# Starting the pair stage token tile by token tile behind the projection, without a barrier, and the ffn in the same way

### Which function is being tuned?

```python
catq = _div_clamp_fp8(cat, proj_smooth)                     # cat: 512 tokens x 4096
x2 = x + einsum('bsi,oi->bso', catq, wproj) * (proj_in_scale * proj_w_scale)
x = layernorm(x2)                                           # xln
xn = (x - mu) * rsqrt(var + LN_EPS) * gamma + beta          # y, turned: yT
h = einsum('bsd,fd->bsf', xn, W1)                           # 128 hidden
pair = relu(h[:, :, None, :] - h[:, None, :, :] + b1)       # 64 x 64 pairs a batch
pair = relu(einsum('bijf,gf->bijg', pair, W2) + b2)
sim = einsum('bijg,og->bijo', pair, W3)[..., 0] + b3[0]
_, top_idx = top_k(sim.at[:, diag, diag].set(0.0), 6)       # mask: 6 of 64
q, k, v = split(einsum('bsd,ed->bse', xn, Wqkv) + bqkv)     # 32 heads of 2
ao = softmax(q k / sqrt(2) + mask) v
x3 = x + (xln + ao Wout + bout)
out = x3 + gelu(layernorm(x3) w1 + b1) w2 + b2              # w1, w2 ternary, 2048 hidden
```

### Which lines change?

Projection: four slots for the head tiles instead of two and three for the split weights instead of two; the loads of heads 2 and 3 are issued ahead of the last store of heads; the loads for the tail are issued behind all loads of the projection. The semaphores of `attend` are cleared by GpSimd behind the third product. The residual and norms move into `sparse_attention`, with no barrier between; rows are turned and hidden rows computed by token tile, the fourth tile inside the pair loop. Half of the products for q, k and v are issued inside the pair loop. The bias and residual add goes from GpSimd to VectorE. Strided reductions over six ranks become adds and maxima of halves. Output products, x3, its norm, the turn and the split for the ffn go by token tile, the high part being cast straight from PSUM, and the barrier ahead of the ffn is gone.

```diff
 # attend, gpsimd
-            tail.norm1.gpsimd(0) ...
-            G.wait_ge(proj.acc_done, 4)
-            G.wait_ge(tail.d_in, 16 * 7)
-            G.wait_ge(proj.high_done, 8)
+            G.wait_ge(proj.part_done, 3)
+            G.wait_ge(proj.high_done, 3)
+            G.wait_ge(proj.low_done, 3)
+            G.wait_ge(proj.cat_in[0], 16 * 2)
             core.clear_stage()
 # attend, sync
-                if n == N - 1:
-                    proj.load_weights(2)
...
+                if n == N - 2:
+                    proj.load_weights(2)
+            SP.wait_ge(u_done, NG * N)
+            proj.load_heads(2)
             proj.load_weights(3)
+            proj.load_heads(3)
             store_outputs(N // 2 - 1)
-            proj.load_heads(2)
-            proj.load_heads(3)
-            SP.wait_ge(o_moved, N)
-            tail.load()
             for k in range(4, 8):
                 proj.load_weights(k)
                 proj.load_heads(k)
+            tail.load()
 # Projection
-        after(SP, self.part_done, k - 1)
+        after(SP, self.part_done, k - 3)          # load_heads: catq[k % 4]
-        after(A, self.part_done, k - 1)
+        after(A, self.part_done, k - 2)           # high: w_hi[k % 3]
 # sparse_attention, tensor
-            PE.wait_ge(tail.norm2.out_done, 4)
-            feat.tensor(1, y, banks)
-            ...
+            for t in range(3):
+                turn_rows(t)
+                hidden(t)
             for item in range(32):
                 ...
+                if item == 1:
+                    turn_rows(3)
+                if item == 3:
+                    hidden(3)
+                if 8 <= item < 24 and item % 2 == 0:
+                    token_rows((item - 8) // 8, (item - 8) // 2 % 4)
             last_layer(7)
+            for t in range(2, 4):
                 for c in range(4):
+                    token_rows(t, c)
             ...
             for t in range(4):
-                mm = PE.matmul(s_ps[:, t, :], aoT[:, t * P:(t + 1) * P], wout[:], start=True, stop=True)
-            mm.then_inc(out_done, 1)
+                PE.wait_ge(ao_moved, t // 2 + 1)
+                PE.matmul(s_ps[:, t, :], aoT[:, t * P:(t + 1) * P], wout[:], start=True, stop=True).then_inc(out_done, 1)
 # sparse_attention, vector
-            V.wait_ge(h_moved, 2)
-            for unit in range(AHEAD):
-                first_layer(unit)
+            tail.residual(0)
+            for t in range(3):
+                tail.middle(t)
+                tail.residual(t + 1)
+                tail.end(t)
+            first_layer(0)
+            first_layer(1)
+            tail.middle(3)
+            first_layer(2)
+            tail.end(3)
             ...
-            V.tensor_reduce(mx[:], sc[:].rearrange("p t x -> p x t"), AX.X, ALU.max).then_inc(s_step, 1)
+            V.tensor_tensor(half[:, :, 0:P], sc[:, 0:3, :], sc[:, 3:6, :], ALU.max).then_inc(s_step, 1)
             ...
-            V.tensor_tensor(x3[:], s_ps[:], xln[:], ALU.add).then_inc(x3_done, 1)
+            def residual(t):
+                V.wait_ge(out_done, t + 1)
+                V.tensor_tensor(x3[:, t, :], s_ps[:, t, :], xln[:, t, :], ALU.add).then_inc(x3_done, 1)
+                V.wait_ge(x3_done, t + 1)
+                norm3.vector_stats(t, x3)
+            residual(0)
+            for t in range(4):
+                if t < 3:
+                    residual(t + 1)
+                norm3.vector_apply(t, x3, xn)
 # ternary_ffn
-            feat.tensor(2, xn, banks)
+            for t in range(4):
+                PE.wait_ge(norm3.out_done, t + 1)
+                after(PE, x_split, t - 1)
+                for c in range(4):
+                    mm = PE.transpose(banks[t % 2][:, c * P:(c + 1) * P], xn[:, t, c * P:(c + 1) * P], core.ident[:])
+                mm.then_inc(x_turned, 1)
 # ... ScalarE casts x_hi from the bank, VectorE subtracts it for x_lo, tile by tile
 # build
         attend(core, tail)
-        nc.all_engine_barrier()
         ...
-        sparse_attention(core, tail, x3, w1, w1_in)
-        nc.all_engine_barrier()
-        ternary_ffn(core, x3, w1, w1_in)
+        sparse_attention(core, tail, x3, xn, norm3, w1, w1_in)
+        ternary_ffn(core, x3, xn, norm3, w1, w1_in)
```

More of the change, by code:

```diff
@@ L380, in attend @@
             norm.place(inner, "a")
+        proj = Projection(core, tail.acc_done)
+        with ExitStack() as late:
+            core.sb(late, "tail_room", [P, 1024])
+            proj.place_more(late)
         x.place_values(stack)
@@ L1057, in vector @@
                 proj.low(k)
[L1058 to L1066, removed]
+            V.tensor_tensor(tail.psc[:], core.row("proj_in_scale"), core.row("proj_w_scale"), ALU.mult).then_inc(tail.x2_done, 1)
+            V.wait_ge(tail.x2_done, 1)
         def scalar():
@@ L1657, in load, with residual, middle, end @@
         self.c.load_late_rows()
+    def residual(self, t):
+        V = self.c.DVE
+        V.wait_ge(self.acc_done, t + 1)
+        V.scalar_tensor_tensor(self.x2[:, t, :], self.sums[t], self.psc[:, 0:1], self.x_sb[:, t, :], ALU.mult,
+                               ALU.add).then_inc(self.x2_done, 1)
+        V.wait_ge(self.x2_done, t + 2)
+        self.norm1.vector_stats(t, self.x2)
+    def middle(self, t):
+        self.norm1.vector_apply(t, self.x2, self.xln)
+        self.c.DVE.wait_ge(self.norm1.out_done, t + 1)
+        self.norm2.vector_stats(t, self.xln)
+    def end(self, t):
+        self.norm2.vector_apply(t, self.xln, self.y)
 class Projection:
     ORDER = (0, 1, 4, 5, 2, 6, 3, 7)
-    def __init__(self, core, o_stored):
-        self.c, self.o_stored = core, o_stored
+    def __init__(self, core, acc_done):
+        self.c, self.acc_done = core, acc_done
         sem = core.sem
-        self.cat_in, self.w_in = [sem("cat_in0"), sem("cat_in1")], [sem("wp_in0"), sem("wp_in1")]
+        self.o_stored = sem("o_stored")
+        self.cat_in, self.w_in = [sem(f"cat_in{i}") for i in range(4)], [sem("wp_in0"), sem("wp_in1")]
         self.high_done, self.low_done = sem("wp_high"), sem("wp_low")
-        self.part_done, self.acc_done = sem("proj_part"), sem("proj_acc")
-    def place(self, stack):
[L1676 to L1680, removed]
+        self.part_done = sem("proj_part")
+    def place_more(self, stack):
+        sb = self.c.sb
+        self.catq = [None, None] + [sb(stack, f"catq{i}", [P, 4, 512], F32R) for i in (2, 3)]
+        self.w_hi = [None, None, sb(stack, "wp_hi2", [P, 4, 512], F32R)]
+        self.w_lo = [None, None, sb(stack, "wp_lo2", [P, 4, 512], F32R)]
+    def place(self, stack):
+        sb = self.c.sb
+        self.w_raw = sb(stack, "wp_raw", [P, 2, 4, 512])
+        for i in range(2):
+            self.catq[i] = sb(stack, f"catq{i}", [P, 4, 512], F32R)
+            self.w_hi[i] = sb(stack, f"wp_hi{i}", [P, 4, 512], F32R)
+            self.w_lo[i] = sb(stack, f"wp_lo{i}", [P, 4, 512], F32R)
     def load_weights(self, k):
@@ L1769, in tensor, with turn_rows, hidden @@
         def tensor():
-            PE.wait_ge(tail.norm2.out_done, 4)
-            feat.tensor(1, y, banks)
[L1772 to L1776, removed]
+            def turn_rows(t):
+                PE.wait_ge(tail.norm2.out_done, t + 1)
+                after(PE, y_moved, t)
+                for c in range(4):
+                    mm = PE.transpose(s_ps[:, 2, c * P:(c + 1) * P], y[:, t, c * P:(c + 1) * P], ident[:])
+                mm.then_inc(y_turned, 1)
+            def hidden(t):
+                if t == 0:
+                    PE.wait_ge(d_in, 16 * 7)
+                PE.wait_ge(y_moved, t + 1)
+                after(PE, h_moved, 2 * (t - 1))
+                cols = slice(t * P, (t + 1) * P)
+                for c in range(4):
+                    mm = PE.matmul(s_ps[:, t % 2, cols], wh[:, c, :], yT[:, c, cols], start=(c == 0), stop=(c == 3))
+                mm.then_inc(h_done, 1)
+            for t in range(3):
+                turn_rows(t)
+                hidden(t)
             def last_layer(group):
@@ L1786, in last_layer, with token_rows @@
                 mm.then_inc(sim_done, 1)
+            def token_rows(t, c):
+                out = s_ps[:, 3 - t // 2, 192 * (t % 2):192 * (t % 2) + 192]
+                PE.matmul(out, yT[:, c, t * P:(t + 1) * P], wqkv[:, c, :], start=(c == 0), stop=False)
+                if c == 3:
+                    if t == 0:
+                        PE.wait_ge(zeroed, 4)
+                    mm = PE.matmul(out, one_row[0:1, :], bqkv[0:1, :], start=False, stop=True)
+                    if t % 2:
+                        mm.then_inc(qkv_done, 1)
             for item in range(32):
@@ L1856, in vector @@
                     first_layer(item // 2 + AHEAD)
+            V.tensor_tensor(xln[:], xln[:], x2[:], ALU.add).then_inc(res_done, 1)
+            V.wait_ge(core.late_in, 16)
+            V.wait_ge(res_done, 1)
+            V.tensor_tensor(xln[:], xln[:], core.row("bout").unsqueeze(1).broadcast_to([P, 4, 512]),
```

(106 more changed lines are left out.)

125 lines of the change are left out of this document (51 added, 74 removed).

### What does the profiler show before the change?

One profiled execution on the slowest core, in us unless ns is written; L12 is line 12 of the kernel. 1 busy time (PEld: TensorE's weight loads), 2 busy tenths in 40 slices (PEclk: granted clock), 3 DMA queues, 4 the chain that ended last, 5 costly groups with the idle time before them and its releaser, 6 DMA issues. The chain is left out here.

```text
span 2039.7 us, 30835 instructions
## 1 busy us (share of the span) xinstructions
PE 1889.2 (93%) x10105; PEld 1602.7 (79%) x10105; DVE 1119.1 (55%) x2977; ACT 953.9 (47%) x1938; POOL 632.1 (31%) x735
## 2 busy tenths in 40 slices
PE   3999999899999999999999999999999999884859
PEld 3778888788888888888888888888888887761337
DVE  6565465545564556455645565656565644435743
ACT  4554444545554555444545454545454544314611
POOL 3234553322232223333333343333333323002010
PEclk8999999999999999999999999999999999997969
DMA  6675444443544445344534453545444534452020
GB/s 196 205 248 169 120 134 152 136 132 111 173 155 127 122 158 174 98 128 152 174 109 145 139 170 109 151 139 164 114 147 140 149 111 135 133 196 83 3 83 21
DMA packets 225824, 280.66 MB, mean 138 GB/s; under 512 B 60346, under 2 KB 131259, under 8 KB 225667
## 3 DMA queue, kind: packets, MB, share of 16 engines
q1 hardware_dynamic: 215170, 277.84, 43.6%
q10 hardware_dynamic: 8448, 0.43, 0.2%
q0 software_dynamic: 2048, 0.43, 0.1%
HBM read 238.85 MB, written 39.22 MB: 136 GB/s over the span
## 5 line engine op out<-in xcount | busy, mean ns | idle before, releaser
L505 PE MATMUL kx_ps<-ctxT_hi,wk_hi 128*128 128x400 f32 (+1 forms) x1024 | 365.5, 357 | 16.2 <-DVE ctxT_lo L295 14.9
L507 PE MATMUL kx_ps<-ctxT_lo,wk_hi 128*128 128x400 f32 (+1 forms) x1024 | 355.7, 347 | 0.0
L509 PE MATMUL kx_ps<-ctxT_hi,wk_lo 128*128 128x400 f32 (+1 forms) x1024 | 355.1, 347 | 0.0
L588 PE MATMUL u_ps<-ctxN_hi,pt_hi 128*128 128x512 f32 (+1 forms) x832 | 341.7, 411 | 9.6 <-DVE pt_lo L826 9.4
L589 PE MATMUL u_ps<-ctxN_lo,pt_hi 128*128 128x512 f32 (+1 forms) x832 | 331.1, 398 | 0.0
L590 PE MATMUL u_ps<-ctxN_hi,pt_lo 128*128 128x512 f32 (+1 forms) x832 | 329.2, 396 | 0.0
L826 DVE TENSOR_TENSOR pt_lo<-t_ps,pt_hi 128x512 fp32r<-128x512 f32 (+1 forms) x256 | 144.5, 586 | 249.1 <-ACT pt_hi L1106 249.0
L1075 ACT ACTIVATE kx_hi<-kx_ps 128x400 fp32r<-128x400 f32 (+1 forms) x256 | 128.9, 504 | 318.7 <-PE kx_ps L509 315.4
L1106 ACT ACTIVATE pt_hi<-t_ps 128x512 fp32r<-128x512 f32 (+1 forms) x256 | 125.4, 522 | 263.0 <-PE t_ps L573 263.0
L753 DVE TENSOR_TENSOR kx_lo<-kx_ps,kx_hi 128x400 fp32r<-128x400 f32 (+1 forms) x256 | 146.6, 573 | 182.1 <-ACT sq L1077 181.5
L808 DVE CUSTOM_DVE_ANT_0 prob<-sc_ps,rstd_bc 128x400 f32<-128x400 f32 (+2 forms) x256 | 136.5, 570 | 142.8 <-PE sc_ps L561 142.8
(11 more groups left out here) (257 smaller groups left out, 3492.3 us busy)
## 6 DMA issues: line engine op xcount, KB each, us to landing
rstd_bc<-scratch_rstd SPq DMA_DIRECT2D x64, 804.0 KB, 6.0
stage<-in_ctx_t SPq DMA_DIRECT2D x96, 267.0 KB, 4.3
stage<-in_ctx_n SPq DMA_DIRECT2D x96, 256.0 KB, 6.1
wk_hi<-scratch_wk_s SPq DMA_DIRECT2D x56, 256.0 KB, 3.2
wk_lo<-scratch_wk_s SPq DMA_DIRECT2D x56, 256.0 KB, 3.7
wv_hi<-scratch_wv_s SPq DMA_DIRECT2D x56, 256.0 KB, 4.7
wv_lo<-scratch_wv_s SPq DMA_DIRECT2D x56, 256.0 KB, 5.7
scratch_own_rows<-out_sb SPq DMA_DIRECT2D x32, 256.0 KB, 2.7
```

Source lines behind the costliest of these rows:

```text
L505: PE.matmul(kx_ps[:, j % 2, 0:w], wk_hi[:, g % 2, i, :], ctxT_hi[:, i, c0:c0 + w], start=(i == 0), stop=False)
L507: PE.matmul(kx_ps[:, j % 2, 0:w], wk_hi[:, g % 2, i, :], ctxT_lo[:, i, c0:c0 + w], start=False, stop=False)
L509: mm = PE.matmul(kx_ps[:, j % 2, 0:w], wk_lo[:, g % 2, i, :], ctxT_hi[:, i, c0:c0 + w], start=False, stop=(i == C - 1))
L588: PE.matmul(u_ps[:], pt_hi[0:w, t % 2, cols], ctxN_hi[0:w, y, :], start=(y == 0), stop=False)
```

### How long did it take before?

| | before |
|---|---|
| median of 3 runs, us | 2040.56 (2038.59 to 2041.77) |
| profiled execution: its time, us | 2042.04 |
| profiled execution: its span in the trace, us | 2039.7 |
| mean granted TensorE clock | 0.974 |
| TensorE busy | 1889.2 us (93%) |
| VectorE busy | 1119.1 us (55%) |
| ScalarE busy | 953.9 us (47%) |
| GpSimd busy | 632.1 us (31%) |
| moved by DMA | 280.66 MB, mean 138 GB/s |

### What did the forecast say?

In the last 270 us no engine is full and the order of hand-overs sets the end; 13 (projection) + 22 (pair stage, net) + 3 (behind it) + 11 (ffn entry) = 49 us gained, so 1991.5 us, range 1983 to 2006.

### Did it help?

New time over old: 0.9768, so faster.

| | before, beside it | changed |
|---|---|---|
| median of 4 runs, us | 2041.16 (2038.59 to 2042.28) | 1993.59 (1990.69 to 1994.44) |
| ratio of the times, 95% interval | | 0.9768 [0.9752, 0.9783] |
| profiled execution: span, us | 2039.7 | 1993.1 |
| mean granted TensorE clock | 0.974 | 0.983 |

The account below looks back on a forecast made before the run.

Parts of the forecast that it names:

- The projection: Projection: with more slots and earlier loads, six products run without a gap; first residual near 1810 to 1812, about 13 us gained.
- The first pair of the pair stage: Pair stage: VectorE's first pair follows the third tile's norm, some 16 us behind the residual, 25 us sooner.
- The pair loop: Pair loop shared with the fourth tile's norm, its moves and token products, three engines nearly full: 3 us given back.
- Half of the token products leaving the path: Behind the pair loop: half of the token products leave the path ahead of the mask's turn, 2 us gained.
- the reductions in halves: Behind the pair loop: adds in halves replace the strided reductions, 1 us gained.
- The ffn's entry: Output products to first ffn product: by tile, no barrier, only the last tile's chain, about 6 us, stays; 11 us gained.
- The rest of the ffn: The ffn: its matmuls and stores stay as they were.
- The way to the other side: TensorE at half clock through the pair loop (35 us lost), projection still waiting (13 lost): 2041 us; chance of slower 0.02.

### Why was the prediction right?

The kernel became 47.57 us faster, where 49 were forecast, and the main cause is the one named: waits between stages, on a path on which no engine was full. The largest part lies between the projection's first residual and the first pair, which went from 41.62 to 15.17 us: 26.45 us, of which the pair loop gave 5.53 back. With the change whole but for the norms, all four of which had to end before the first turn, that stretch was 24.59 us and the kernel took 2004.36 us, 10.8 more. So the barrier, the semaphore clears and the turn of all tiles at once were worth 17.0 us together, and starting by token tile 9.4. Of the 17.0, moving the clears alone gave 6.2 at the first pair; how the rest parts between barrier and turn no run shows. The projection's load waits were the next part: the kernel before with the new slots and load order alone took 2025.89 us beside 2040.59. The third was the entry of the ffn: with output products, norm and turn put back whole, with a barrier, the stretch from the first output product to the first ffn product took 24.77 us instead of 15.34, and the profiled span ended 9.07 us later (6.2 us by the medians, which alone would not be clear of noise).

Term by term, each stage counted between two instructions of the profiled executions:

- The projection was to give 13 us and gave 15.45. TensorE had waited 6.62 and 5.30 us for head tiles ahead of two of the eight products. Now the earlier of these two waits 1.80 us, for its weight split and not for a load, as forecast, and the later one does not wait. The term was sized too small: the forecast put the first residual 34 to 36 us behind the start of the earlier one, and it came after 33.5. The forecast's own figures, with four whole products and a half ahead of that residual at 7.25 us each, give 32.6. The waits are not the whole of what was won: of idle time between the last six products 11.7 us went (13.45 before, with 1.53 ahead of a third product, and 1.80 now). Most of the rest is the clock. Behind each of the two waits TensorE ran at half clock for a while (granted 0.76 from 1780 to 1790 and 0.78 from 1810 to 1820), with 18 matmuls 0.427 us apart instead of 0.227, an estimated 3.6 us; in the changed kernel the clock stays at 1.00.
- The first pair of the pair stage was to come 25 us sooner after the residual, some 16 us behind it. It came 15.17 behind: 26.45 us. But the forecast gave the whole stand-still ahead of the pair stage in the kernel before, 13.16 us, to the clearing of semaphores. 119 clears (8.7 us, begun beside the last norm) took 7.5 of it, and the barrier's drain on GpSimd another 5.3. With the clears alone moved out of the way the kernel took 2034.98 us instead of 2040.59: 8.2 us gained at the barrier, 1.8 of them lost again in hidden products at half clock.
- The pair loop was to give 3 us back and gave 5.53; this is the term that was missed by most, 2.53 us. An even half is one of sixteen VectorE steps that follow the second layer of pairs. 3.16 us of the loss lie ahead of the first even half, which now comes 10.03 us behind the first pair (6.87 before), with the fourth tile's norm among the pairs on VectorE and TensorE at half clock from 1831.9 to 1835.3. The half clock does not come in every execution: in the runs with four banks for the ffn's turn and with all token products behind the loop, which have the same code up to there, the clock stayed at 1.00, and the first even half followed the first pair after 9.19 and 9.20 us. So about 0.8 of the 3.16 is the clock. The third tile's hidden products, in the changed kernel and then in the run with the token products behind the loop, have the same idle time ahead of them:

```profile
1831.97 2.08 PE L1788 MATMUL s_ps_d<-yT_d,wh_d 128*128 128x128 f32 x8 [3.48 <-ACT yT_d L1988]
```

```profile
1828.65 1.16 PE L1788 MATMUL s_ps_d<-yT_d,wh_d 128*128 128x128 f32 x8 [3.48 <-ACT yT_d L1986]
```

  The other 2.37 us lie in the loop (45.96 us from its first to its last even half, 43.59 before). Some 1.5 of these are the fourth tile's moves on ScalarE, as the start times of VectorE's first steps in the timeline of the changed kernel show:

```profile
1835.74 0.75 DVE L1889 TENSOR_SCALAR pair<-b_ps_d,cols 128x512 f32<-128x512 f32 x1 [0.75 <-PE b_ps_d L1820]
1838.68 0.74 DVE L1889 TENSOR_SCALAR pair<-b_ps_d,cols 128x512 f32<-128x512 f32 x1
...
1842.64 0.75 DVE L1889 TENSOR_SCALAR pair<-b_ps_d,cols 128x512 f32<-128x512 f32 x1 [0.95 <-PE b_ps_d L1820]
1846.02 0.75 DVE L1889 TENSOR_SCALAR pair<-b_ps_d,cols 128x512 f32<-128x512 f32 x1 [0.36 <-PE b_ps_d L1820]
```

  The first period is 2.94 us; then come 3.96 and 3.38, with VectorE waiting for TensorE and TensorE for ScalarE: 1.0 and 0.4 us too long. The other 0.9 are the token products (those for q, k and v): with all of them behind the loop it took 45.09 us.
- Half of the token products leaving the path was to give 2 us and gave nothing: 75.93 us from the first even half to the output products with them in the loop, 75.47 with all of them behind it. What they spare behind the loop leaves TensorE idle for 1.91 us ahead of the mask's turn; its clock falls, and 32 gathers take 5.44 us instead of 3.81. The stretch behind the loop is shorter all the same, by 2.84 us, or by 2.43 with the token products behind the loop. That is left to the reductions in halves (forecast: 1 us) and what else changed there; no run parted these.
- The ffn's entry was to give 11 us and gave 9.13 (24.47 to 15.34). Of the last tile's chain it was said that about 6 us stay behind the output products; 8.15 stayed (15.34 less 7.19). The step left out is the turn's two banks: the third tile's turn waits 2.81 us until VectorE, busy with the norms, has taken the first tile's low part. With a bank for each tile the entry took 13.82 us.
- The rest of the ffn was to stay, and took 66.09 us instead of 65.74.

The way to the other side that was named, TensorE at half clock through the pair loop and a projection that still waits, did not come: the mean granted clock was 0.98 in the window 1835 to 1845 and 1.00 in 1850 to 1860, and the whole projection ran at the full one. Its sum was off as well: 38 us of TensorE's work that take 76 lose 38 us and not 35, and 1991.5 with 35 and 13 on top is 2039.5 and not 2041.

The mechanism of the forecast held, and its sum was better than its parts by luck: projection and first pair gave 3.9 us more than forecast, and the loop and the ffn's entry 4.4 us less; with 0.5 us less in the rest, the errors came to 1.0 us of 49 together.

### What carries over to other kernels?

Where engines are busy half the time and a barrier stands between stages, look in the trace for what the engines do that counts as no work, and at what each tile of the next stage really needs: ahead of this pair stage 17 us were the barrier, the clears and a turn of everything at once, and 9 more came from starting on the tiles that were ready. Idle time of TensorE can cost more than its own length, since the products behind it may run at half clock (3.6 us in this projection). Work that is moved into a full loop is paid there (5.5 us here), and work that is taken off TensorE may leave it idle ahead of its next step, where its clock can fall and take back what was won (32 gathers took 1.6 us longer here). Size each overlap by the engine that is full in that stretch, and count the banks through which the tiles have to pass.

### What did the runs show of the hardware?

- A clear of a semaphore takes GpSimd 0.073 us, so that 119 of them took 8.7 us ahead of a barrier at which the other engines waited; in GpSimd's idle time they held nothing up.
- A barrier's drain on GpSimd took 5.29 us in the kernel before, where the last instruction of work on it, a power of a 128x1 tile, had ended 8 us earlier. With the clears moved forward the drain ended 5.3 us behind the last power. At the barrier ahead of the ffn the last instruction was an add of 4.50 us, and the drain took 4.60, only 0.1 beyond it. The Trainium skill, in "PSUM — Partial Sum Buffer", section "Engine vs sequencer instructions", says that a drain waits until its engine is fully idle; the trace agrees for the add. What the 5.3 us behind a power are is left open.
- GpSimd's small steps of a norm slow down under VectorE's subtraction of pairs. In the changed kernel's timeline of GpSimd, two steps ahead of the pairs, and then three beside the pairs that VectorE builds from 1825.71 on:

```profile
1823.87 0.22 POOL L1595 TENSOR_SCALAR tve_d<-tmv_d 128x1 f32<-128x1 f32 x1 [1.61 <-DVE tmv_d L1584]
1824.17 0.57 POOL L1597 TENSOR_TENSOR trstd_d<-tve_d,minus_half 128x1 f32<-128x1 f32 x1
...
1825.96 1.40 POOL L1597 TENSOR_TENSOR trstd_d<-tve_d,minus_half 128x1 f32<-128x1 f32 x1
1831.83 1.10 POOL L1595 TENSOR_SCALAR tve_d<-tmv_d 128x1 f32<-128x1 f32 x1 [4.47 <-DVE tmv_d L1584]
1833.01 1.40 POOL L1597 TENSOR_TENSOR trstd_d<-tve_d,minus_half 128x1 f32<-128x1 f32 x1
```

  The power goes from 0.57 to 1.40 us, and the add of epsilon from 0.22 to 1.10. The Trainium skill, in "Advanced Engine Details and Errata", section "GPSIMD Details", says that GpSimd shares an interface for reads and one for writes with VectorE and conflicts with its instructions that have two inputs in SBUF; the subtraction has two such inputs, and the trace agrees.
- At full clock the ffn's matmuls of 128x512 follow each other every 0.2267 to 0.2269 us in the kernel before and in the three runs that kept its whole entry, and every 0.2313 to 0.2314 us in the changed kernel and the three runs with the entry by tile (means over the longest unbroken series, 242 to 246 matmuls); over 256 matmuls that would be 1.2 us. Why is left open.
